# Adding the causal mask of the row maxima on VectorE instead of TensorE

## What was changed

The mask matmul that followed the diagonal piece's matmul is gone. For a diagonal piece VectorE now runs one `tensor_tensor_reduce`: it adds a mask to the piece, writes the sum back to PSUM, and puts the maximum of it into `part_max`. The mask tile is 512 wide, zero but for its last 128 columns. The second pass's mask matmul stays and takes the fp16 identity in the place of the bf16 one. The two small transposes of the gate's weights and of a bias become one, from a shared tile. VectorE's hardware loop over seven pairs is written out.

```diff
@@ -266,16 +266,15 @@
         wo = sb("wo", [P, 2, PAIRS * C], F16)
         w1T = sb("w1T", [P, 2, BLOCKS * P], F16)
         w2T = sb("w2T", [P, 2, BLOCKS * C], F16)
-        wg_raw = sb("wg_raw", [EXPERTS, C])
         wgT = sb("wgT", [P, 2, EXPERTS], F16)
         bg_bc = sb("bg_bc", [P, EXPERTS])
-        b1_raw = sb("b1_raw", [BLOCKS, P])
+        small_raw = sb("small_raw", [EXPERTS + BLOCKS, C])
+        wg_raw, b1_raw = small_raw[0:EXPERTS, :], small_raw[EXPERTS:EXPERTS + BLOCKS, :]
         b1T = sb("b1T", [P, BLOCKS])
         b2_sb = sb("b2_sb", [EXPERTS, C])
         ident = sb("ident", [P, P])
         ident16 = sb("ident16", [P, P], F16)
-        identb = sb("identb", [P, P], BF16)
-        mask_qk = sb("mask_qk", [P, P], BF16)
+        mask_qk = sb("mask_qk", [P, CH], BF16)
         mask_kq = sb("mask_kq", [P, P], BF16)
         part_max = sb("part_max", [P, NT, NCH])
         row_max = sb("row_max", [P, NT])
@@ -387,9 +386,9 @@
                              x[0, g * CH:(g + 1) * CH, :].rearrange("(t p) c -> p t c", p=P)).then_inc(in_x[g], DMA)
             sp.dma_start(raw_q, w_q).then_inc(in_w, DMA)
             sp.dma_start(raw_kv, w_kv_up).then_inc(in_w, DMA)
-            sp.dma_start(wg_raw[:, :], Wg).then_inc(in_small, DMA)
+            sp.dma_start(wg_raw, Wg).then_inc(in_small, DMA)
             sp.dma_start(b2_sb[:, :], b2).then_inc(in_small, DMA)
-            sp.dma_start(b1_raw[:, :], b1.rearrange("e (s p) -> (e s) p", p=P)).then_inc(in_small, DMA)
+            sp.dma_start(b1_raw, b1.rearrange("e (s p) -> (e s) p", p=P)).then_inc(in_small, DMA)
             sp.dma_start(bg_bc[:, :], bg.rearrange("(o e) -> o e", o=1).broadcast_to([P, EXPERTS])) \
                 .then_inc(in_small, DMA)
 
@@ -516,11 +515,8 @@
                     elif i == 0:
                         pe.wait_ge(for_max[h], (p + 1) * FOR_MAX)
                     n = min(CH, (t + 1) * P - g * CH)
-                    diag = g == t // TPC
                     last = nc.tensor.matmul(dst[:, 0:n], ops[h][:, QA, t * P:(t + 1) * P],
-                                            ops[h][:, KA, g * CH:g * CH + n], start=True, stop=not diag)
-                    if diag:
-                        last = nc.tensor.matmul(dst[:, n - P:n], identb[:, :], mask_qk[:, :], start=False, stop=True)
+                                            ops[h][:, KA, g * CH:g * CH + n], start=True, stop=True)
                 elif kind == "row":
 
                     if len(w) == 3:
@@ -543,8 +539,8 @@
                         last = nc.tensor.transpose(dst[:, j * P:(j + 1) * P], src, ident[:, :])
                 elif kind == "gate":
                     pe.wait_ge(in_small, 4 * DMA)
-                    nc.tensor.transpose(dst[:, 0:EXPERTS], wg_raw[:, :], ident[0:EXPERTS, 0:EXPERTS])
-                    last = nc.tensor.transpose(dst[:, P:P + BLOCKS], b1_raw[:, :], ident[0:BLOCKS, 0:BLOCKS])
+                    last = nc.tensor.transpose(dst[:, 0:EXPERTS + BLOCKS], small_raw[:, :],
+                                               ident[0:EXPERTS + BLOCKS, 0:EXPERTS + BLOCKS])
                 last.then_inc(work_done, 1)
 
             def score(n, p, u):
@@ -571,7 +567,7 @@
                     part = dst[:, at:at + (TPC - j) * P]
                     nc.tensor.matmul(part, ops[h][:, KA, keys], ops[h][:, QA, qs], start=True, stop=False)
                     if kb >= c * TPC:
-                        nc.tensor.matmul(part[:, 0:P], identb[:, :], mask_kq[:, :], start=False, stop=False)
+                        nc.tensor.matmul(part[:, 0:P], ident16[:, :], mask_kq[:, :], start=False, stop=False)
                     last = nc.tensor.matmul(part, ops[h][0:KB, KBS, keys], ops[h][0:KB, QB, qs], start=False, stop=True)
                 last.then_inc(scores, 1)
 
@@ -978,12 +974,16 @@
                     t, i = (w1T, i) if i < BLOCKS * P else (w2T, i - BLOCKS * P)
                     ins = lo_part(t[:, 1, i:i + CH], src[:, :], WS, t[:, 0, i:i + CH])
                 elif kind == "gate":
-                    nc.vector.tensor_copy(b1T[:, :], src[:, P:P + BLOCKS])
+                    nc.vector.tensor_copy(b1T[:, :], src[:, EXPERTS:EXPERTS + BLOCKS])
                     ins = lo_part(wgT[:, 1, :], src[:, 0:EXPERTS], WS, wgT[:, 0, :])
                 elif kind == "max":
                     _, h, t, g, i = w[:5]
                     n = min(CH, (t + 1) * P - g * CH)
-                    ins = nc.vector.tensor_reduce(part_max[:, t, g:g + 1], src[:, 0:n], AX.X, ALU.max)
+                    if g == t // TPC:
+                        ins = nc.vector.tensor_tensor_reduce(src[:, 0:n], src[:, 0:n], mask_qk[:, CH - n:CH], 1.0, NEG, ALU.add, ALU.max,
+                                                             accum_out=part_max[:, t, g:g + 1])
+                    else:
+                        ins = nc.vector.tensor_reduce(part_max[:, t, g:g + 1], src[:, 0:n], AX.X, ALU.max)
                 elif kind == "row":
 
                     n = NT
@@ -1053,7 +1053,7 @@
                     do_work(0, 0, [0] * WORK_BANKS, item, 0)
             far = UB + LEAD + 1
             steps_of(0, [[]] + LEAD_STEPS, -1, far)
-            with dve.Fori(0, PAIRS - 1) as p:
+            for p in range(PAIRS - 1):
                 steps_of(p, BODY_STEPS, LEAD, far)
             steps_of(PAIRS - 1, LAST_STEPS, LEAD, UB)
 
@@ -1211,11 +1211,12 @@
             nc.gpsimd.memset(fill[:, 0, :], 0.0)
             nc.gpsimd.memset(fill[:, 1, :], 1.0).then_inc(consts, 1)
             pool.wait_ge(consts, 1)
-            for t in (ident, ident16, identb):
+            for t in (ident, ident16):
                 last = nc.gpsimd.affine_select(out=t[:, :], in_=fill[:, 1, :], pattern=[[-1, P]], compare_op=ALU.is_equal,
                                                fill=0.0, base=0, channel_multiplier=1)
             last.then_inc(consts, 2)
-            nc.gpsimd.affine_select(out=mask_qk[:, :], in_=fill[:, 0, :], pattern=[[-1, P]], compare_op=ALU.is_ge,
+            nc.gpsimd.memset(mask_qk[:, 0:CH - P], 0.0)
+            nc.gpsimd.affine_select(out=mask_qk[:, CH - P:CH], in_=fill[:, 0, :], pattern=[[-1, P]], compare_op=ALU.is_ge,
                                     fill=NEG, base=0, channel_multiplier=1)
             nc.gpsimd.affine_select(out=mask_kq[:, :], in_=fill[:, 0, :], pattern=[[1, P]], compare_op=ALU.is_ge,
                                     fill=NEG, base=0, channel_multiplier=-1).then_inc(consts, 2)
```

## The computation

```python
latent_kv = x @ w_kv_down
k, v = split(latent_kv @ w_kv_up)            # 16 heads of 64
q = x @ w_q
att = einsum('bqhd,bkhd->bhqk', q, k) * 64 ** -0.5
att = where(causal, att, -inf)
y = einsum('bhqk,bkhd->bqhd', softmax(att), v)
x = layernorm(x + y @ w_out)
w, idx = top_k(x @ Wg.T + bg, 2); w = softmax(w)
h = relu(einsum('td,ehd->eth', x, W1) + b1)
y = einsum('eth,eoh->eto', h, W2) + b2
out = layernorm(x + sum over the 2 chosen experts of w * y)
```

## The kernel as it stood

| | before |
|---|---|
| median of 3 runs | 882.08 us (879.72 to 882.75) |
| the profiled execution | 880.95 us |
| its span in the profile | 879.0 us |
| TensorE (PE) busy | 825.7 us (94%) |
| VectorE (DVE) busy | 714.8 us (81%) |
| ScalarE (ACT) busy | 465.4 us (53%) |
| GpSimd (POOL) busy | 425.3 us (48%) |
| granted TensorE clock, mean | 0.979 |

### One profiled run, no edit

One profiled execution on the slowest core, in us unless ns is written; L12 is line 12 of the kernel. 1 busy time (PEld: TensorE's weight loads), 2 busy tenths in 40 slices (PEclk: granted clock), 3 DMA queues, 4 the chain that ended last, 5 costly groups with the idle time before them and its releaser, 6 DMA issues. The chain is left out here.

```text
span 879.0 us, 28465 instructions
## 1 busy us (share of the span) xinstructions
PE 825.7 (94%) x11311; PEld 564.0 (64%) x11311; DVE 714.8 (81%) x1506; ACT 465.4 (53%) x814; POOL 425.3 (48%) x409
## 2 busy tenths in 40 slices
PE   6789999999999999999999999999999699789995
PEld 2356767676766666766676667666776475467773
DVE  4989897989898989888888988888989553656678
ACT  4335655565655565556555555555565473324442
POOL 5725464446554645555455545554646371103431
PEclk9999999999999999999999999999999899979998
DMA  4600303030303030303031212211130300000001
GB/s 136 140 11 2 74 2 83 1 74 2 83 1 74 2 83 2 74 6 79 2 73 26 59 20 55 44 40 40 36 64 12 121 3 1 1 1 2 0 0 48
DMA packets 17408, 34.67 MB, mean 39 GB/s; under 512 B 2432, under 2 KB 10016, under 8 KB 17184
## 3 DMA queue, kind: packets, MB, share of 16 engines
q1 hardware_dynamic: 15728, 31.55, 16.0%
q10 hardware_dynamic: 1584, 1.64, 0.6%
HBM read 5.53 MB, written 1.05 MB: 7 GB/s over the span
## 5 line engine op out<-in xcount | busy, mean ns | idle before, releaser
L1253 POOL TENSOR_TENSOR prob_lo<-prob 128x512 f16<-128x512 f32 (+1 forms) x352 | 364.2, 1041 | 325.5 <-ACT prob L832 322.9
L832 ACT ACTIVATE prob<-bank 128x512 f32<-128x512 f32 (+1 forms) x576 | 328.8, 573 | 242.9 <-PE bank L575 236.5
L986 DVE TENSOR_REDUCE part_max<-bank 128x1 f32<-128x512 f32 (+3 forms) x640 | 353.8, 601 | 28.4 <-PE bank L523 23.5
L520 PE MATMUL bank<-ops 128*128 128x512 f16 (+3 forms) x640 | 219.9, 349 | 7.5 <-DVE oT L940 3.1
L572 PE MATMUL bank<-ops 128*128 128x512 f16 (+3 forms) x640 | 222.6, 348 | 1.7 <-DMA ops<-max_rows 1.7
L575 PE MATMUL bank<-ops 96*128 96x512 f16 (+3 forms) x640 | 220.8, 350 | 0.0
L592 PE MATMUL bank<-v_ext,prob 128*128 128x64 f16 x2176 | 211.6, 194 | 0.0
L591 PE MATMUL bank<-v_ext,prob 128*128 128x65 f16 x2176 | 211.3, 193 | 0.1
L1016 DVE TENSOR_TENSOR prob_lo<-prob 128x512 f16<-128x512 f32 x224 | 161.6, 727 | 45.8 <-ACT prob L832 44.3
L591 PEld LDWEIGHTS bank<-v_ext,prob 128*128 128x128 bf16 x2176 | 172.9, 99 | 34.8 <-issue 4.3
L592 PEld LDWEIGHTS bank<-v_ext,prob 128*128 128x128 bf16 x2176 | 156.4, 97 | 33.4 <-issue 0.3
(11 more groups left out here) (153 smaller groups left out, 1048.7 us busy)
## 6 DMA issues: line engine op xcount, KB each, us to landing
ops<-pair_qk SPq DMA_DIRECT2D x62, 256.0 KB, 5.3
ops<-pair_qk SPq DMA_DIRECT2D x15, 512.0 KB, 4.7
w_cur<-w_all ACTq DMA_DIRECT2D x7, 192.0 KB, 2.2
x_sb<-in_L_attn_x_dram SPq DMA_DIRECT2D x4, 256.0 KB, 4.5
oT<-in_L_attn_w_kv_up_dram SPq DMA_DIRECT2D x1, 1024.0 KB, 8.3
ops<-pair_qk SPq DMA_DIRECT2D x8, 128.0 KB, 3.0
pair_qk<-in_L_ffn_W_dram SPq DMA_DIRECT2D x1, 1024.0 KB, 10.4
out_dram<-ops SPq DMA_DIRECT2D x4, 256.0 KB, 2.3
```

The costliest lines, as they stand in the source:

```text
L520: last = nc.tensor.matmul(dst[:, 0:n], ops[h][:, QA, t * P:(t + 1) * P], ops[h][:, KA, g * CH:g * CH + n], start=True, stop=not diag)
L832: nc.scalar.activation(prob[:, n % RING, 0:width], score_bank[n % 2][:, 0:width], ACT.Exp).then_inc(exps, 1)
L986: ins = nc.vector.tensor_reduce(part_max[:, t, g:g + 1], src[:, 0:n], AX.X, ALU.max)
L1253: nc.gpsimd.tensor_tensor(prob_lo[:, n % RING, 0:width], src, hi_of(src), ALU.subtract).then_inc(lo_pool, 1)
```

## On the chip

Run time stayed within half a per cent, up by 0.47%.

The changed kernel takes 885.68 us (median of 7 runs, 884.05 to 887.49) where the kernel before takes 879.72 us beside it (7 runs): the ratio is 1.0047, 95% interval 1.0032 to 1.0061. It is slower by half a per cent. The profiled execution has a span of 884.2 us.

What follows compares the result with a forecast made beforehand. TensorE, busy 94% of the span, was taken as the bound; each of 16 phases would shrink by 0.4 to 0.7 us, some lost as waits, 7 us in all, giving 875 us, range 864 to 894.

Steps and rivals of the forecast that it cites:

- 256 mask matmuls at 0.055 us: TensorE, nearly all in the maxima's stretches: removing them frees 14 us, 0.9 us in each phase.
- Adding and taking the maximum: VectorE, 256 of 640 reductions: the two-input instruction's element work is free, 0.60 us of pace for 512 like the reduction.
- the delivery of the maximum: VectorE, handing over each new instruction's maximum: estimated at 0.05 us each, 0.8 us in a phase.
- VectorE has 1.5 us of room in 30: Each of 16 maxima phases: VectorE then needs 29.3 us, TensorE 28.8; the phase shrinks by 0.4 to 0.7 us.
- Writing the loop out: VectorE's loop: removes register work and a branch seven times, already hidden behind back-to-back instructions; given nothing.
- The way to the other side: VectorE's new instruction costs 0.2 us more, 3.2 us a phase; TensorE waits; about 900 us; chance of slower 0.30.

## Looking back

### Why the prediction was wrong

**The main cause of the loss.** The prediction was 7 us faster and the kernel became 0.47% slower, 885.68 us beside 879.72. The kernel works on 8 pairs of heads, seven of them in a repeated body; a head's phase is the time from its first exponential to the next head's. In the second head of each of the seven bodies, one subtraction of VectorE (the part of the probabilities that bf16 leaves out) starts 0.05 us after GpSimd has begun the same work on another tile, and takes 1.53 us instead of 0.68. It lies on VectorE's full queue just ahead of the row of maxima (the finished maxima of all queries, which the next head's scores need), for which TensorE waits. The next head's first exponential follows the last step of that row by 3.98 us, or 3.99, in the kernel before, in the changed one, in the changed one with that subtraction issued later, and in the kernel before with the same move; the row itself comes at 36.74, 37.26, 36.59 and 37.20 us of the phase. With that one subtraction issued two instructions later and nothing else altered, the changed kernel took 880.04 us in the place of 885.68, 0.9981 of the kernel before in the place of 1.0047. Between these two traces 4.2 us lie in the seven bodies. The lower mean TensorE clock does not explain the loss as a whole: the profiled executions had a mean granted clock of 0.979 before and 0.972 after, and 0.968 with the subtraction moved, whose span was the shortest of the three (879.0, 884.2 and 878.4 us). Both operands of this subtraction lie in SBUF. The Trainium skill, GPSIMD Engine Reference, section 1 (Specifications), states that GpSimd's SBUF interfaces are shared with VectorE and that instructions of VectorE with two SBUF inputs contend for them; the trace agrees, and shows the sizes: whichever of the two starts second takes longer, and by how much depends on how close behind it starts. VectorE 0.05 us behind GpSimd takes 1.53 for 0.68 us; GpSimd 0.05 us behind VectorE takes 1.53 for 1.04 us, and 0.23 us behind it 1.36.

**The main cause of the missing gain.** Little of the 14 us taken from TensorE comes through while VectorE's queue sets the end of the maxima. With the mask dropped and no new instruction in its place the kernel took 881.47 us beside 881.41 for the kernel before; the lengthened subtraction was there too, 1.54 us. With that collision gone from the seven bodies, but with the new instruction, the gain was 0.2% (0.9981, 0.9963 to 1.0000), of the 1.6% that 14 us are. With VectorE relieved in both kernels, by reducing only half of the keys of each piece without the diagonal, the same removal gained 13.5 us (869.61 to 856.14).

Point by point:

- *256 mask matmuls at 0.055 us are 14 us of TensorE.* Right: 13.5 us came through, 0.053 us each, once VectorE was out of the way. The 56.1 us for which the profile lists these matmuls, 219 ns each, were not their price.
- *Adding and taking the maximum costs no more than taking the maximum; the delivery of the maximum costs 0.05 us.* The first half was right, and the second too high. The read of the accumulator lasts 0.14 us, but the next instruction starts with it. The new instruction's pace (from its start to the next one's) is 0.21, 0.33, 0.47 and 0.60 us for the four widths, within 0.01 us of the reduction's, and its direct price is 0.27 us in a pair of heads, read against the kernel with a plain reduction in its place.
- *VectorE has 1.5 us of room in 30, so a phase shrinks by 0.4 to 0.7 us.* This is the step that failed. It set two sums of busy time against each other, 29.3 against 28.8 us, as if both engines could use every gap, and let one stretch of 30 us, which lies in the first head of a pair, stand for all 16 phases. VectorE's room was in waits for TensorE at the beginning of the maxima, and of the 0.9 us that TensorE no longer needed, these gave back 0.33 us in a first head (45.10 to 44.77 us); from 60 to 680 us its waits for TensorE's scores fell from 24.1 to 17.5 us. In a second head TensorE was up to 0.76 us ahead of the kernel before and lost it at the row of maxima, where its waits went from 2.2 to 11.4 us in all: the phase went from 40.73 to 41.24 us.
- *All other times of VectorE stay as they are.* It was taken for granted, and did not hold: its 208 subtractions of 512 went from 726 to 756 ns on average. That is 6.2 us in all; the collision, 0.85 us in each of seven bodies, is 6.0 us of VectorE's time.
- *Writing the loop out is worth nothing.* It was so in the kernel before: alone it gave 0.9989 (0.9972 to 1.0006).
- *The way to the other side is a new instruction that is 0.2 us dearer, for about 900 us.* The side was right and the reason was not: it is 0.01 us dearer, and the larger price came from two subtractions that the change doesn't touch, 0.67 us in a pair of heads (what the move gave back) beside 0.27 for the instruction. Its sum was off too: 31.7 us where 30 are there, 16 times, is 27 us, nearer to 909 than to 900. That 885.68 us lies in the range of 864 to 894 was luck: neither of the two ways gave it.

Of the 5.2 us between the two traces, 1.3 us lie in the seven bodies, where second heads lost 0.51 us each and first heads gave back 0.33. In the last pair, 1.9 us are in the first head, where VectorE has three lengthened subtractions (1.56, 1.06 and 1.17 us). 1.5 us are in the second head, where the two traces differ in TensorE's clock: from 690 to 725 us the granted clock was 0.90 before and 0.85 after, with two levels of 1.2 and 2.4 GHz in it, behind a wait of about 7 us for the experts' weights in both. What made the slow stretch longer stays open, and the three subtractions there were not moved, so what the last pair lost is seen and not tested.

The runs with one subtraction moved also show how VectorE's queue sets the time by itself. In the kernel before the same move let a reduction wait 0.38 us for its matmul, and the kernel was 0.34% slower (1.0014 to 1.0055), with TensorE's program unchanged.

### What to carry to other kernels

Where two engines are both nearly full in a stretch (here 29.7 and 28.5 of 30 us), ask which one's queue ends last at the next point where they meet, and expect from relieving the other no more than the first one's waits for it; a kernel with the suspected engine relieved (here by leaving out half of the keys in most of its reductions) shows in one run what is withheld. Subtractions of VectorE and of GpSimd on SBUF tiles that start close together (here 0.05 to 0.52 us apart) are a cost that moves with other changes: list an engine's longest instances of a form in both traces, not only the mean, and look at what the other engine began just before. Then one such instruction may be moved in its queue, ahead of or behind the other engine's; the move itself can open a new wait.

### What the hardware showed beyond that

The add with maximum from PSUM, with its result written back to PSUM, took 690 ns for 512 elements, 9 ns more than the plain reduction (681), and the 140 ns of its accumulator read were hidden under the next instruction. Two subtractions of 128x512, one of VectorE (0.68 us alone) and one of GpSimd (1.04 us alone), that met were in these cases both over about 1.58 us after the first had started, whichever it was. VectorE 0.05, 0.42 and 0.52 us behind took 1.53, 1.17 and 1.06 us; GpSimd 0.05 and 0.23 us behind took 1.53 and 1.36 us. So the order decides which engine loses the time, and the engine with room should be the second.
